# Carrying semaphore waits on the instructions themselves, on all engines

**Trace summary.** One profiled execution on the slowest core, in us unless ns is written; L12 is line 12 of the kernel. 1 busy time (PEld: TensorE's weight loads), 2 busy tenths in 40 slices (PEclk: granted clock), 3 DMA queues, 4 the chain that ended last, 5 costly groups with the idle time before them and its releaser, 6 DMA issues.

```text
span 290.0 us, 7129 instructions; the slowest of 8 cores (284.8 to 290.0 us)
## 1 busy us (share of the span) xinstructions
PE 254.1 (88%) x2256; PEld 190.2 (66%) x2256; DVE 194.4 (67%) x343; ACT 152.7 (53%) x257; POOL 147.7 (51%) x271
## 2 busy tenths in 40 slices
PE   0477899996999979879999999899999999989990
PEld 0365567464556656457657686698757889979980
DVE  1437998657558657666876788888584618685842
ACT  3020183765485855862656657566468654533640
POOL 2630041424135343350375448648459949987775
PEclk9997558997799988995999999999999999997996
DMA  7876496371163350360062133010120121301012
GB/s 190 200 259 219 130 248 211 118 238 57 38 224 116 112 189 6 84 217 2 0 226 79 43 139 110 17 43 2 55 76 25 40 77 55 95 0 55 21 36 72
DMA packets 20371, 29.91 MB, mean 103 GB/s; under 512 B 4032, under 2 KB 10176, under 8 KB 20160
## 3 DMA queue, kind: packets, MB, share of 16 engines
q1 hardware_dynamic: 20336, 29.47, 32.0%
HBM read 12.16 MB, written 3.28 MB: 53 GB/s over the span
## 4 chain that ended last, share of the span: by engine, by line
PE 59%; DMA 16%; DVE 8%; SPq 6%; issue 5%; ACT 2%; POOL 2%; DVEq 0%; POOLq 0%; ACTq 0%
PE pair L562 58%; DMA k_rows<-staged_lo 5%; DMA edge_copy<-edge_rows 3%; SPq L505 3%; DVE row_max L856 3%; DMA k_rows<-edge_copy 2%; PE pair L565 2%; DMA x<-x 1%; DMA q_rows<-max_lo 1%; POOL h_lo L1001 1%; DMA recips<-recip_bounce 1%; ACT probs L792 1%; SPq L516 1%; DMA attn<-pv_t 1%; DVE row_max L853 1%
## 5 line engine op out<-in xcount | busy, mean ns | idle before, releaser
L984 POOL TENSOR_SCALAR_AFFINE_SELECT probs<-probs 128x256 f32<-128x256 f32 (+1 forms) x112 | 49.7, 461 | 102.9 <-ACT probs L792 102.6
L792 ACT ACTIVATE probs<-pair 128x1024 f32<-128x1024 f32 x80 | 79.5, 1023 | 29.9 <-PE pair L562 29.3
L562 PE MATMUL pair<-k_rows,q_rows 63*128 63x128 f32 (+3 forms) x256 | 42.7, 399 | 11.3 <-DMA k_rows<-staged_lo 8.2
L856 DVE TENSOR_REDUCE row_max<-pair 128x2 f32<-128x1024 f32 x32 | 39.0, 1220 | 14.9 <-PE pair L562 14.7
L858 DVE TENSOR_REDUCE row_max<-pair 128x8 f32<-128x1024 f32 x32 | 39.0, 1218 | 7.9 <-PE pair L562 7.4
L562 PE MATMUL pair<-q_rows,k_rows 64*128 64x128 f32 (+3 forms) x256 | 38.5, 375 | 3.6 <-DMA q_rows<-max_lo 2.1
L562 PEld LDWEIGHTS pair<-k_rows,q_rows 63*128 63x128 f32 x256 | 25.1, 215 | 23.5 <-issue 22.4
L562 PE MATMUL pair<-probs,v_ones 128*32 128x128 f32 (+3 forms) x512 | 40.1, 437 | 0.4 <-ACT pv_t L801 0.2
L1001 POOL TENSOR_TENSOR h_lo<-h_fulls,h_hi 128x256 fp32r<-128x256 f32 x48 | 34.3, 736 | 5.8 <-ACT h_hi L828 5.5
L562 PEld LDWEIGHTS pair<-q_rows,k_rows 64*128 64x128 f32 x256 | 22.2, 196 | 17.6 <-issue 15.3
L819 ACT ACTIVATE h_fulls<-pair 128x256 f32<-128x256 f32 x48 | 18.4, 384 | 19.5 <-PE pair L562 17.1
(11 more groups left out here) (79 smaller groups left out, 452.2 us busy)
## 6 DMA issues: line engine op xcount, KB each, us to landing
q_rows<-staged_hi SPq DMA_DIRECT2D x16, 256.0 KB
k_rows<-staged_hi SPq DMA_DIRECT2D x16, 256.0 KB, 2.7
xt_sb<-x_turned SPq DMA_DIRECT2D x8, 256.0 KB, 4.0
q_rows<-staged_lo SPq DMA_DIRECT2D x8, 256.0 KB
k_rows<-staged_lo SPq DMA_DIRECT2D x8, 256.0 KB, 3.0
attn<-pv_t SPq DMA_DIRECT2D x16, 128.0 KB
x<-x SPq DMA_DIRECT2D x4, 512.0 KB, 4.9
recips<-recip_bounce SPq DMA_DIRECT2D x8, 256.0 KB
```

Of the source, the lines that this page charges most:

```text
L562: return tensor.matmul(o, lhs, rhs, start=start, stop=stop, skip_group_check=True, **kw)
L792: scalar.activation(probs[g][:, tile, :, :], pair[:, :, :], ACT.Exp, scale=scale).then_inc(s_exp, 1)
L856: vector.tensor_reduce(maxima[:, MAXIMA, g, :, tile // 2, 3], pair[:, :, :], AX.X, ALU.max).then_inc(s_row_max, 1)
L984: made = pool.affine_select(out=diagonal, in_=diagonal, compare_op=ALU.is_ge, fill=0.0, base=0, pattern=[[0, diagonal.shape[1]], [1, P]], ...
```

**Old kernel.**

| what | value |
|---|---|
| time, median of 3 runs | 292.81 us (291.38 to 292.86) |
| the profiled execution's own time | 291.65 us |
| its span on the slowest core (core 7) | 290.0 us |
| spans of the 8 cores | 284.8 to 290.0 us |
| instructions on core 7, all kinds | 7129 |
| TensorE (PE) busy | 254.1 us, 88% |
| VectorE (DVE) busy | 194.4 us, 67% |
| ScalarE (ACT) busy | 152.7 us, 53% |
| GpSimd (POOL) busy | 147.7 us, 51% |
| chain that ended last | PE 59%, DMA 16%, DVE 8%, SPq 6%, issue 5%, ACT 2%, POOL 2% |

**Reference program.**

```python
def _L0_attn_ref(x, Wqkv, Wout):            # x: 32 x 512 x 256, 16 heads of 16
    q, k, v = jnp.split(x @ Wqkv, 3, axis=-1)
    logits = jnp.einsum('bihd,bjhd->bhij', q, k) * scale
    logits = logits + SLOPES[None, :, None, None] * rel[None, None, :, :]
    logits = jnp.where(causal[None, None, :, :], logits, -jnp.inf)
    attn = jax.nn.softmax(logits, axis=-1)
    out = jnp.einsum('bhij,bjhd->bihd', attn, v).reshape(Bc, Tc, Dc)
    return out @ Wout

def _L0_ffn_ref(x, w_gate, w_up, w_down):   # int weights times 1/127, hidden 768
    ...
    h = jax.nn.silu(gate) * up
    return jnp.einsum('bsh,dh->bsd', h, wd)

x = L0_attn_x
x = _layernorm(x + _L0_attn_ref(x, L0_attn_Wqkv, L0_attn_Wout), axis=-1)
x = _layernorm(x + _L0_ffn_ref(x, L0_ffn_w_gate, L0_ffn_w_up, L0_ffn_w_down), axis=-1)
```

**Modification.**

`Once.wait_ge` no longer issues anything. It notes the wait, and `Once.ride` places the noted ones when the next instruction is issued: the last is put on that instruction, and the ones ahead of it are put two by two on event instructions. Every matmul, transpose, activation, vector and GpSimd operation and DMA that follows a wait now goes through `ride`.

```diff
 class Once:
     def __init__(self, engine):
-        self.engine, self.reached = engine, {}
+        self.engine, self.reached, self.standing = engine, {}, []
 
     def wait_ge(self, sem, value):
         if value > self.reached.get(sem.name, 0):
             self.reached[sem.name] = value
-            self.engine.wait_ge(sem, value)
+            self.standing = [w for w in self.standing if w[0].name != sem.name] + [(sem, value)]
+
+    def ride(self, issue, *args, **kw):
+        waits, self.standing = self.standing, []
+        for n in range(0, len(waits) - 1, 2):
+            event = self.engine.wait_ge(*waits[n])
+            if n + 1 < len(waits) - 1:
+                event._wait_ge(*waits[n + 1])
+        made = issue(*args, **kw)
+        if waits:
+            made._wait_ge(*waits[-1])
+        return made
...
             def mm(o, lhs, rhs, start, stop, **kw):
-                return tensor.matmul(o, lhs, rhs, start=start, stop=stop, skip_group_check=True, **kw)
+                return e.ride(tensor.matmul, o, lhs, rhs, start=start, stop=stop, skip_group_check=True, **kw)
 
             def turn(o, i):
-                return tensor.transpose(o, i, ident[0:i.shape[0], 0:i.shape[0]])
+                return e.ride(tensor.transpose, o, i, ident[0:i.shape[0], 0:i.shape[0]])
...
-                    scalar.activation(hi, source, ACT.Copy).then_inc(s_hi, 1)
+                    e.ride(scalar.activation, hi, source, ACT.Copy).then_inc(s_hi, 1)
...
-                        sync.dma_start(rows[r::4, :, :].bitcast(F32),
+                        e.ride(sync.dma_start, rows[r::4, :, :].bitcast(F32),
                                        (staged_hi, staged_lo)[part][:, side, :].bitcast(F32)).then_inc(s_gathered[z][side], 16)
```

More of the change, by code:

```diff
@@ L473, in _ @@
                     for c in range(kd):
-                        sync.dma_start(xt_sb[:, c, :], x_t[n, c * P:(c + 1) * P, :]).then_inc(s_x[c], 16)
+                        e.ride(sync.dma_start, xt_sb[:, c, :], x_t[n, c * P:(c + 1) * P, :]).then_inc(s_x[c], 16)
                 elif kind == "load_residual":
@@ L486, in _ @@
                     for raw, rows in zip(ffn_raw, ffn_rows):
-                        sync.dma_start(raw, rows).then_inc(s_ffn_in, 16)
+                        e.ride(sync.dma_start, raw, rows).then_inc(s_ffn_in, 16)
                 elif kind == "fill_edges":
@@ L492, in _ @@
                     for rows, side in ((q_rows[z], 0), (k_rows[z], 1)):
-                        sync.dma_start(rows[3::4, :, :].bitcast(F32),
+                        e.ride(sync.dma_start, rows[3::4, :, :].bitcast(F32),
                                        edge_copy[z, side].rearrange("s e p t -> (s e) p t")).then_inc(s_edge[z], 16)
@@ L508, in _ @@
                         e.wait_ge(s_edge[z], 16 * edge_fills)
-                        sync.dma_start(rows[MAX_LO_ROW::HALF, :, :].bitcast(F32), edge_copy[z, 0, :, EDGE_ROWS - 2, :, :]).then_inc(s_gathered[z][side], 16)
+                        e.ride(sync.dma_start, rows[MAX_LO_ROW::HALF, :, :].bitcast(F32), edge_copy[z, 0, :, EDGE_ROWS - 2, :, :]).then_inc(s_gathered[z][side], 16)
                 elif kind == "store_max":
@@ L515, in _ @@
                     for row, source in ((MAX_HI_ROW, max_hi), (MAX_LO_ROW, max_lo)):
-                        sync.dma_start(q_rows[u % 2][row::HALF, 2 * g:2 * g + 2, :].bitcast(F32),
+                        e.ride(sync.dma_start, q_rows[u % 2][row::HALF, 2 * g:2 * g + 2, :].bitcast(F32),
                                        source[:, g, :].bitcast(F32)).then_inc(s_max_stored[u % 2][g], 16)
@@ L525, in _ @@
                         e.wait_ge(s_recip, n_recip["recip", u - 2])
-                    sync.dma_start(sums[z][half, :], pv_t[g][1::2 * HEAD_DIM, :].rearrange("h (a n) -> h a n", n=sums[z].shape[1])).then_inc(s_unpacked[z][g], 16)
-                    sync.dma_start(attn[z][half, :], pv_t[g][0::2, :]).then_inc(s_unpacked[z][g], 16)
+                    e.ride(sync.dma_start, sums[z][half, :], pv_t[g][1::2 * HEAD_DIM, :].rearrange("h (a n) -> h a n", n=sums[z].shape[1])).then_inc(s_unpacked[z][g], 16)
+                    e.ride(sync.dma_start, attn[z][half, :], pv_t[g][0::2, :]).then_inc(s_unpacked[z][g], 16)
                 elif kind == "send_recip":
@@ L546, in _ @@
                     wide = bass.AP(tensor=r.tensor, offset=r.offset, ap=[list(r.ap[0]), [0, HEAD_DIM], list(r.ap[1])])
-                    sync.dma_start(recips[z][:, :], wide).then_inc(s_recip_fetched[z], 16)
+                    e.ride(sync.dma_start, recips[z][:, :], wide).then_inc(s_recip_fetched[z], 16)
                 elif kind == "store_out":
@@ L551, in _ @@
                     e.wait_ge(s_norm2, 2 * n_norm2["norm2", b, part])
-                    sync.dma_start(out[b, part * 2 * P:(part + 1) * 2 * P, :].rearrange("(t p) d -> p t d", p=P),
+                    e.ride(sync.dma_start, out[b, part * 2 * P:(part + 1) * 2 * P, :].rearrange("(t p) d -> p t d", p=P),
                                    result[part][:, :, :]).then_inc(s_result_out[part], 16)
@@ L778, in _ @@
                         e.wait_ge(s_pv, n_pv["pv", 2 * b - 3, 1, 1])
-                    scalar.activation(v_ones[b % 2][:, t0:t0 + 2, :, :, 0],
+                    e.ride(scalar.activation, v_ones[b % 2][:, t0:t0 + 2, :, :, 0],
                                       bank.rearrange("p (t h d) -> p t h d", t=2, d=HEAD_DIM), ACT.Copy).then_inc(s_values, 1)
@@ L791, in _ @@
                         e.wait_ge(*weights_split(W_PARTS - 1))
-                    scalar.activation(probs[g][:, tile, :, :], pair[:, :, :], ACT.Exp, scale=scale).then_inc(s_exp, 1)
+                    e.ride(scalar.activation, probs[g][:, tile, :, :], pair[:, :, :], ACT.Exp, scale=scale).then_inc(s_exp, 1)
                 elif kind == "pv_copy":
@@ L800, in _ @@
                         e.wait_ge(s_unpacked[(u - 1) % 2][g], ((u - 1) // 2 + 1) * 16 * 2)
-                    scalar.activation(pv_t[g][:, :], bank, ACT.Copy).then_inc(s_pv_copy, 1)
+                    e.ride(scalar.activation, pv_t[g][:, :], bank, ACT.Copy).then_inc(s_pv_copy, 1)
                 elif kind == "attn_hi":
@@ L808, in _ @@
                         e.wait_ge(s_work, n_work["out", u // 2 - 1, 2])
-                    scalar.activation(attn_hi[:, u % 2, :], attn[u % 2][:, :], ACT.Copy).then_inc(s_attn_hi, 1)
+                    e.ride(scalar.activation, attn_hi[:, u % 2, :], attn[u % 2][:, :], ACT.Copy).then_inc(s_attn_hi, 1)
                 elif kind == "tanh":
@@ L827, in _ @@
                         e.wait_ge(s_work, n_work[before])
-                    scalar.activation(h_hi[:, m, :], h_full[(n_h_hi[step] - 1) % H_BUFFERS][:, :], ACT.Copy).then_inc(s_h_hi, 1)
+                    e.ride(scalar.activation, h_hi[:, m, :], h_full[(n_h_hi[step] - 1) % H_BUFFERS][:, :], ACT.Copy).then_inc(s_h_hi, 1)
         @block.vector
@@ L840, in _ @@
                     e.wait_ge(s_hi, n_hi[("split_hi",) + key])
-                    vector.tensor_tensor(lo, source, hi.bitcast(F32), ALU.subtract).then_inc(s_lo, 1)
+                    e.ride(vector.tensor_tensor, lo, source, hi.bitcast(F32), ALU.subtract).then_inc(s_lo, 1)
                 elif kind == "row_max":
@@ L852, in _ @@
                     if tile == 4:
-                        vector.tensor_reduce(maxima[:, MAXIMA, g, :, :, 1], pair[:, :, :].rearrange("p s (a n) -> p s a n", a=2),
+                        e.ride(vector.tensor_reduce, maxima[:, MAXIMA, g, :, :, 1], pair[:, :, :].rearrange("p s (a n) -> p s a n", a=2),
                                              AX.X, ALU.max).then_inc(s_row_max, 1)
                     elif tile % 2 == 0:
-                        vector.tensor_reduce(maxima[:, MAXIMA, g, :, tile // 2, 3], pair[:, :, :], AX.X, ALU.max).then_inc(s_row_max, 1)
+                        e.ride(vector.tensor_reduce, maxima[:, MAXIMA, g, :, tile // 2, 3], pair[:, :, :], AX.X, ALU.max).then_inc(s_row_max, 1)
                     else:
-                        vector.tensor_reduce(maxima[:, :, g, :, tile // 2, 0].rearrange("p b s -> p s b"),
+                        e.ride(vector.tensor_reduce, maxima[:, :, g, :, tile // 2, 0].rearrange("p b s -> p s b"),
                                              pair[:, :, :].rearrange("p s (b n) -> p s b n", n=P), AX.X, ALU.max).then_inc(s_row_max, 1)
@@ L876, in _ @@
                         e.wait_ge(s_recip_sent[z], (u // 2) * 16)
-                    vector.reciprocal(small_recips[z][:, :], sums[z][:, :]).then_inc(s_recip, 1)
+                    e.ride(vector.reciprocal, small_recips[z][:, :], sums[z][:, :]).then_inc(s_recip, 1)
                 elif kind == "residual1":
@@ L896, in _ @@
                     for t in range(t0, t0 + 2):
-                        made = vector.bn_stats(stats1[:, t, :], x1[b % 2][:, t, :])
+                        made = e.ride(vector.bn_stats, stats1[:, t, :], x1[b % 2][:, t, :])
                     made.then_inc(s_stats1, 1)
@@ L900, in _ @@
```

(40 more changed lines are left out.)

20 lines of the change are left out of this document (10 added, 10 removed).

**Predicted.** The prediction took TensorE, busy 88% of the span, to bound the kernel; about 60 late hand-overs saving 0.05 us each made 3 us, so 292.8 - 3 = 289.8 us, range 285.5 to 293.2.

**After the run.** The edit saved 3.2% of the run time.

The changed kernel took 282.09 us (median of 4 runs, 281.43 to 284.91) beside 292.1 us for the kernel before: a ratio of 0.968, 95% interval 0.960 to 0.977. Measured once more on another occasion it took 280.18 us, ratio 0.963 (0.955 to 0.971). A time is the median of all runs of a kernel, a ratio that of its fast runs alone, since whatever the kernel the cores of a die are slower in some runs, at a lower clock. The profiled execution took 282.53 us; its span is 281.0 us on the slowest core (core 6).

A forecast was written before the change was run, and what follows sets the result against it.

The forecast's parts named there:

- waits long fulfilled are free on a full TensorE: In `down`, pairs of matmuls with a new wait start 0.23 us apart, so removing events there should give nothing.
- The term of the sum that was too small: Chain hand-overs that a wait ends: about 60, each saving 0.05 us, 3 us in all.
- the event's own part: Event instruction's share of the gap between a late release and the start: estimated a third to a half, 0.04 to 0.06 us.
- The count of 60: Of the chain's 455 pieces, most being successive matmuls, about 60 were counted as hand-overs that a wait ends.
- The way to the other side: Carried waits stop early weight loading: some 300 TensorE steps at 0.02 us lose 6 us, giving 296 us; slower by over 0.5%: 0.12.

The follow-up runs named there:

- run 24: Not a label ("another run", "24 such event instructions"): changed kernel plus 24 event instructions on long-reached values ahead of step ("scores", 0, 5); 279.66 us, ratio 0.958.

**Why the prediction had the direction right and the size wrong.**

The prediction was faster by 3 us, to 289.8 us with a range of 285.5 to 293.2; the kernel took 282.1 us, 10 us less than before (ratio 0.968).

**The main cause.** The gain comes from the last wait being carried by the instruction that needs it. With the event instructions (separate wait instructions) back in nearly their old number, but on values long reached and the last wait still carried, the kernel took 282.2 us (ratio 0.972); with two waits on each event and none carried it took 289.5 us (ratio 0.997, interval 0.993 to 1.001). Each of the five kinds of late hand-over that were measured got shorter: ScalarE to VectorE 102 to 32 ns, VectorE to TensorE 146 to 55 ns, VectorE to GpSimd 166 to 94 ns, ScalarE to GpSimd 143 to 82 ns, VectorE to SyncE 75 to 28 ns. The Trainium skill, "Perfetto Trace Analysis", section "Per-engine timelines", has a mechanism that fits: an instruction for an engine is decoded and pushed into a wait queue, and waits there, while an instruction of the sequencer alone is waited for in the sequencer, and only then is the next one fetched and decoded. The traces fit this in so far as a step of 61 to 91 ns falls away ahead of the work of TensorE, VectorE and GpSimd; they don't show the queue itself.

**That waits long fulfilled are free on a full TensorE** was right. Pairs of matmuls in `down`, each with a new wait, start 0.23 us apart before and after, and the 960 matmuls from the 1060th to the 2020th, at full clock in both kernels, went from 101.5 to 100.3 us; with event instructions on values long reached put back, 202 of them on TensorE in this stretch, it took 100.0 us. In another run 24 such event instructions in a row, 2.7 us of them, vanished behind matmuls issued earlier.

**The term of the sum that was too small** is that of the hand-overs, 60 at 0.05 us each. The prediction held that no row shows the event's own part, and took it for a third to a half of the gap, 0.04 to 0.06 us. A narrow window of the chain that ended last does show it. First the kernel before on core 7, then the changed one on core 6 (start us, length us, what; DVEq L286 is an event instruction in VectorE's sequencer):

```profile
24.09 0.03 issue
24.11 0.02 DVEq L286
24.13 0.04 issue
24.18 1.24 DVE row_max L856
```

```profile
24.19 0.02 issue
24.21 2.36 DVE row_max L295 x2
```

From the start of the event to the start of the work are 24.18 - 24.11 = 0.07 us. Over all cores the part that went is 43% to 69% of the gap: 0.07 us in the middle of the five kinds, 0.09 us into TensorE. The count of 60 lies at the low end. The same chain of core 7 has 85 event instructions of VectorE, ScalarE, SyncE and GpSimd, in 64 places, and 17 gaps of 0.12 us and more ahead of a matmul; the chain of the changed kernel has 11 event instructions. That makes 81 hand-overs, and 62 to 86 in the chains of the other cores. At 0.07 us each the 81 are worth 5.7 us, where the prediction had 3 us (an estimate, since not every place saves the same).

**The step that was missing** is TensorE's clock. The prediction left it out, though the clock row of the profile before has several slices at 0.5 to 0.8 of full speed. In the kernel before, TensorE stood still for 2.07 us at 66 us (core 7) behind a store of row maxima, and the granted clock was 0.68 in the stretch from 70 to 80 us; in the changed kernel the idle time at that place was 0.15 us and the clock stayed at 1.00. Time at half clock (1.2 instead of 2.4 GHz) fell from 33.5 to 22.5 us in the mean of the cores, over several runs of both kernels on one chip. A pause of 3.9 us put back at that place in the changed kernel, by 40 event instructions on a value long reached, gave a half-clock stretch there on all eight cores, where one had it without the pause, and made the kernel 4.5 us slower, 284.65 us beside 280.18. Taking the pause out of the kernel before, by issuing two loads later, took the half clock away there on all eight. That kernel was no faster (ratio 0.996, interval 0.991 to 1.001), since TensorE now stood still for 0.67 to 4.54 us at a later matmul. "TensorE: Matmul & The Clock Gate" in the Trainium skill, Part 1, says that a monitor sets the clock by how busy the array has lately been; these runs agree, with 0.68 behind the pause and 1.00 without it.

**How the gain divides** is an estimate. The mean span of the cores fell from 286.0 to 275.8 us on one chip, by 10.1 us. The run with the pause put back gives 0.37 us for each us at half clock, if all that the pause doesn't account for is put down to the clock; 11.0 us less at half clock would then make 4.1 us and leave 6.0 us. Within the matmuls behind the pause alone the price reads lower. In the kernel before they took 10.6 us with 5.8 us at half clock, and 9.0 us with none when the two loads were issued later, which is 0.27; in the changed kernel they took 10.4 us on the two cores with 6.3 us at half clock and 9.2 us on the six with none, which is 0.20. So 2 to 4 us of the gain come by the clock, and 6 to 8 us directly, by the shorter hand-overs and by DMAs that are issued earlier.

**The pauses shrink by more than the hand-overs ahead of them.** The pause at 66 us lost 1.9 us on core 7. Between the transpose of the row maxima and the matmul that needs them stand four hand-overs, good for some 0.3 us. The rest is the DMA: from the issue of the last store to the start of the matmul it was 68.14 - 64.23 = 3.9 us before and 63.88 - 62.07 = 1.8 us after. SyncE issues two residual loads of 512 KB shortly ahead of that store (8 KB). The second load was issued 2.9 us ahead of it before and 4.1 us after, took 6.4 and 6.0 us to land, and so landed 3.5 us after the store's issue before and 1.9 us after (means of eight cores). With these loads issued behind the store, in the old kernel, that pause was gone on all cores. The engines other than TensorE are enough for the longer lead: with all of them carrying their waits and TensorE not, it was 4.1 us; with TensorE alone carrying, 3.6 us. With event instructions on values long reached put back it was only 3.4 us, the pause was there on all eight cores (1.8 us in the mean), and still the kernel took 282.2 us. So the loss of this one pause isn't needed for most of the gain.

**The way to the other side**, that a wait on a matmul would hold its weight loads back, cost nothing that shows: with TensorE alone carrying its waits the kernel took 286.7 us, ratio 0.988 (0.979 to 0.997).

**What to carry to other kernels.**

A wait should ride on the instruction that needs it, and of several waits, by the same reasoning, the one that is fulfilled last (which one is carried was not varied here); count the hand-overs on the critical path, not the event instructions. Read the gap between a release and the start behind it off two rows, and where the busy engine is TensorE, look at the clock row next to its idle times: a shorter pause may pay a second time in the clock. Moving a DMA out of the way of one wait pays only if it isn't then in the way of the next: here the same two loads went with 2 us of idle time at one matmul, and issued later with up to 4.5 us at another.

**What the runs showed of the hardware that was not expected.**

An event instruction between a late release and the work costs 47 to 91 ns, according to the engine, more than half of most hand-overs; as the traces record it, the instruction itself takes 51 ns on TensorE and 17 to 21 ns on the others. On a value long reached it costs the sequencer's time: rows of them on TensorE follow one another by 0.11 us. There 24 of them were hidden behind matmuls issued earlier (0.26 us of idle time), while 40 of them (4.3 us) at a place without such a supply stopped TensorE for 3.87 us; and put back on all engines they cut the lead of a load over a store from 4.0 to 3.4 us. The same program on eight cores finds TensorE pausing between 0.14 and 2.14 us at one and the same matmul of the changed kernel, waiting for a DMA. The two cores with the longest pauses (1.76 and 2.14 us) have a half-clock stretch of 6.8 us there, the other six have none. Of the 6.9 us between the slowest core (281.0 us, clock 0.945) and the fastest (274.1 us, 0.969), 2.7 us arise in the stretch around that matmul (340 to 460).
